# Expert weights of a sequence by a plain SyncE DMA, addressed by a register, in place of a GpSimd gather

### What does this kernel compute?

```python
h = relu(flat @ Wi.T + bi)
for l in range(2):
    shared = (einsum('nd,shd->snh', h, Ws[l]) + bs[l][:, None, :]).mean(axis=0)
    routed = zeros_like(h)
    for e in range(16):
        routed += where((route == e)[:, None], h @ Wr[l, e].T + br[l, e], 0.0)
    h = relu(shared + routed + h)
out = h @ Wo.T + bo
```

### Which lines change?

The gather of `expert_w` leaves GpSimd's program, and with it GpSimd's waits for `ffn_ps_ready` and for the stored table. SyncE reads the row number of the sequence from `index_all` into a register and copies 128 rows from there with one plain DMA; for sequence s+3 it does so ahead of the store of output s. The wait for the arrival moves from VectorE's first step of a front to TensorE's step 10 (the first matmul with the weights) and to ScalarE's step 10 (the first use of the bias). `RUN` is another name for `SEQS`; the hunks left out only put it in its place.

```diff
@@ -352,10 +353,26 @@
                 hold(sp, s)
                 sp.dma_start(out[bass.ds(s, 1), :, :].rearrange("a t d -> t (a d)"), out_sb[:, :]).then_inc(out_stored, 16)
 
-            with sp.Fori(0, SEQS) as s:
+            def expert(s, first=False):
+
+                if not first:
+                    sp.wait_ge(ffn_ps_ready, s)
+                    hold(sp, s)
+                row = sp.value_load(index_all[0:1, bass.ds(s, 1), 3:4], min_val=0, max_val=EXPERTS * 128)
+                sp.dma_start(expert_w[:, :], expert_table[bass.ds(row, 128), :]).then_inc(expert_arrived, 16)
+
+            sp.wait_ge(cur_ready, 1)
+            sp.wait_ge(experts_stored, 16)
+            expert(0, first=True)
+            expert(1)
+            expert(2)
+            with sp.Fori(0, RUN - 3) as i:
+                expert(i + 3)
+                store(i)
+            for s in range(RUN - 3, RUN):
                 store(s)
-            sp.wait_ge(out_stored, 16 * SEQS)
-            sp.wait_ge(experts_stored, 16)
+            sp.wait_ge(out_stored, 16 * RUN)
+            sp.wait_ge(expert_arrived, 16 * RUN)
 
 
         @block.gpsimd
...
@@ -370,11 +387,8 @@
                 if not first:
                     pool.wait_ge(emb_used, s)
                     hold(pool, s)
-                    pool.wait_ge(ffn_ps_ready, s)
-                    hold(pool, s)
                 for n, table in enumerate((emb2, emb3, emb4)):
                     gather(emb[:, n, :], table, index_cur[:, n:n + 1]).then_inc(emb_loaded, 16)
-                gather(expert_w[:, :], expert_table, index_cur[:, 3:4]).then_inc(expert_arrived, 16)
 
             def head_rows(s, h):
                 pool.wait_ge(index_ready, s * GATHERED + h + 1)
...
@@ -382,13 +396,12 @@
                 for k in range(TOP):
                     gather(rows[:, h, k, :], kv_table, row_index[:, h, k:k + 1]).then_inc(rows_loaded[h], 16)
 
-            pool.wait_ge(experts_stored, 16)
             token_rows(0, first=True)
             token_rows(1)
             for h in range(GATHERED):
                 head_rows(0, h)
             token_rows(2)
-            with pool.Fori(0, SEQS - 2) as i:
+            with pool.Fori(0, RUN - 2) as i:
                 for h in range(GATHERED):
                     pool.wait_ge(kv_done, i * GATHERED + h + 1)
                     hold(pool, i)
...
@@ -396,10 +409,9 @@
                     if h == GATHERED // 2 - 1:
                         token_rows(i + 3)
             for h in range(GATHERED):
-                pool.wait_ge(kv_done, (SEQS - 2) * GATHERED + h + 1)
-                head_rows(SEQS - 1, h)
-            pool.wait_ge(emb_loaded, 48 * (SEQS + 1))
-            pool.wait_ge(expert_arrived, 16 * (SEQS + 1))
+                pool.wait_ge(kv_done, (RUN - 2) * GATHERED + h + 1)
+                head_rows(RUN - 1, h)
+            pool.wait_ge(emb_loaded, 48 * (RUN + 1))
 
 
 
...
@@ -484,6 +496,9 @@
                     n = step - 9
                     act.wait_ge(hid_ps_ready, 3 * s + n + 1)
                     hold(act, s)
+                    if n == 1:
+                        act.wait_ge(expert_arrived, 16 * s + 16)
+                        hold(act, s)
                     bias = {} if n == 0 else {"bias": expert_w[:, 2 * HID + n - 1:2 * HID + n]}
                     nc.scalar.activation(hidT[:, n, :], front_b[:, 128 * n:128 * n + 128], ACT.Relu, **bias).then_inc(hid_ready, 1)
 
...
@@ -673,8 +688,6 @@
             def front(s, step):
                 if step == 0:
                     dve.wait_ge(emb_loaded, 48 * s + 48)
-                    hold(dve, s)
-                    dve.wait_ge(expert_arrived, 16 * s + 16)
                     hold(dve, s)
                     v.tensor_copy(index_cur[:, :], index_all[:, bass.ds(s + 1, 1), :].rearrange("p a c -> p (a c)")).then_inc(cur_ready, 1)
                     v.tensor_scalar(h0[:, :], emb[:, 0, :], C[:, C_GRAM:C_GRAM + 1], None, ALU.mult)
...
@@ -1078,6 +1091,9 @@
                     n = step - 10
                     pe.wait_ge(hid_ready, 3 * s + n + 1)
                     hold(pe, s)
+                    if n == 0:
+                        pe.wait_ge(expert_arrived, 16 * s + 16)
+                        hold(pe, s)
                     mm(front_b[:, 128 * (n + 1):128 * (n + 2)], expert_w[:, n * HID:(n + 1) * HID], hidT[:, n, :],
                        start=True, stop=True).then_inc(hid_ps_ready, 1)
                 elif step == 12:
```

More of the change, by code:

```diff
@@ L37 @@
 SEQS, TOK, DIM = 128, 128, 64
+RUN = SEQS
 GRAMS = (2, 3, 4)
@@ L624, in _ @@
                 dense(-1, t)
-            with act.Fori(0, SEQS - 2) as i:
+            with act.Fori(0, RUN - 2) as i:
                 for u in range(HEADS):
@@ L637, in _ @@
                     if u > 0 and step == 0:
[L638 to L642, removed]
+                        codes(RUN - 1, u)
+                    back(RUN - 2, u, step)
+                    dense(RUN - 2, u * STEPS + step)
+                    select(RUN - 1, u, step)
+                    unit_diagonals(RUN - 2, u, step)
             for u in range(HEADS):
                 for step in range(STEPS):
-                    back(SEQS - 1, u, step)
+                    back(RUN - 1, u, step)
                     if u * STEPS + step < GROUPS:
-                        dense(SEQS - 1, u * STEPS + step)
-                    unit_diagonals(SEQS - 1, u, step, last_seq=True)
+                        dense(RUN - 1, u * STEPS + step)
+                    unit_diagonals(RUN - 1, u, step, last_seq=True)
         @block.vector
@@ L1011, in _ @@
             body(0)
-            with dve.Fori(1, SEQS - 2) as i:
+            with dve.Fori(1, RUN - 2) as i:
                 body(i)
@@ L1015, in _ @@
                 for step in range(STEPS):
[L1016 to L1019, removed]
+                    select(RUN - 1, u, step)
+                    backs(RUN - 2, u, step)
+                    dense(RUN - 2, u * STEPS + step)
+            out_free(RUN - 2)
             carry()
@@ L1022, in _ @@
                 for step in range(STEPS):
-                    backs(SEQS - 1, u, step)
+                    backs(RUN - 1, u, step)
                     if u * STEPS + step < GROUPS:
-                        dense(SEQS - 1, u * STEPS + step)
-            out_free(SEQS - 1)
-            back_end(SEQS - 1)
+                        dense(RUN - 1, u * STEPS + step)
+            out_free(RUN - 1)
+            back_end(RUN - 1)
         @block.tensor
@@ L1256, in step_end @@
                     scores(s, u)
-                if t > 0 and (not isinstance(s, int) or s < SEQS - 1 or t <= GROUPS):
+                if t > 0 and (not isinstance(s, int) or s < RUN - 1 or t <= GROUPS):
                     dense_sum_before(s, t)
@@ L1301, in _ @@
             body(0)
-            with pe.Fori(1, SEQS - 2) as i:
+            with pe.Fori(1, RUN - 2) as i:
                 body(i)
@@ L1306, in _ @@
                     if u > 0 and step == 0:
[L1307 to L1310, removed]
+                        codes(RUN - 1, u)
+                    step_start(RUN - 2, u, step)
+                    dense_pairs(RUN - 2, u * STEPS + step)
+                    step_end(RUN - 2, u, step)
             for u in range(HEADS):
                 for step in range(STEPS):
-                    step_start(SEQS - 1, u, step)
+                    step_start(RUN - 1, u, step)
                     if u * STEPS + step < GROUPS:
-                        dense_pairs(SEQS - 1, u * STEPS + step)
-                    step_end(SEQS - 1, u, step)
-            back_end(SEQS - 1)
+                        dense_pairs(RUN - 1, u * STEPS + step)
+                    step_end(RUN - 1, u, step)
+            back_end(RUN - 1)
 def kernel(**inputs):
```

### What did one profiled run look like?

The page is one execution under the profiler, slowest core; times in us unless marked ns, Lnnn a source line. Parts: engine busy times, 40 slices in busy tenths (PEclk is TensorE's granted clock), DMA queues, the critical chain, the costliest instruction groups (busy, mean ns, idle before and its releaser), DMA issues.

```text
span 16550.9 us, 366769 instructions
## 1 busy us (share of the span) xinstructions
PE 13256.8 (80%) x86403; PEld 11400.2 (69%) x86403; DVE 12016.8 (73%) x57270; ACT 8651.5 (52%) x31873; POOL 12483.6 (75%) x12808
## 2 busy tenths in 40 slices
PE   4888888788877878888877878888878887787787
PEld 4776767677766766677766766766667676666676
DVE  5777777777777777777777777777777777777776
ACT  3555555555555555555555555555555555555554
POOL 4777777777777777777777777777777777777777
PEclk8887887888788888788888887888888888888888
DMA  2222222222222222222222222222222222222222
GB/s 63 52 52 52 52 52 52 52 52 52 52 52 52 52 52 52 52 52 52 52 52 52 52 52 52 52 52 52 52 52 52 52 52 52 52 52 52 52 52 51
DMA packets 439122, 866.30 MB, mean 52 GB/s; under 512 B 224984, under 2 KB 227900, under 8 KB 437196
## 3 DMA queue, kind: packets, MB, share of 16 engines
q0 software_dynamic: 411792, 835.85, 19.8%
q1 hardware_dynamic: 25660, 16.59, 0.4%
HBM read 845.17 MB, written 6.44 MB: 51 GB/s over the span
## 4 chain that ended last, share of the span: by engine, by line
POOL 70%; issue 24%; PE 3%; DVE 2%; POOLq 1%; DVEq 1%; DMA 0%; SPq 0%; ACT 0%; ACTq 0%
POOL rows L364 67%; POOL emb L364 2%; PE kv_ps L1199 1%; POOL expert_w L364 1%; PE pair_ps L1165 1%; PE dense_ps L1178 0%; DMA expert_w<-expert_table,index_cur 0%; DVE pair_weight L741 0%; POOLq L313 0%; PE turn_ps L1227 0%; PE turn_ps L1226 0%; POOLq L380 0%; DVE rest L760 0%; PE turn_ps L1243 0%; PE turn_ps L1239 0%
## 5 line engine op out<-in xcount | busy, mean ns | idle before, releaser
L364 POOL DMA_INDIRECT rows<-in_kv_table,row_index x12288 | 11994.8, 976 | 3819.2 <-issue 3738.2
L576 ACT ACTIVATE diag<-C,weight 128x128 f32<-128x128 f32 x12288 | 3889.8, 390 | 0.0
L565 ACT ACTIVATE pair_exp<-pair_ps 128x256 f32<-128x256 f32 x4096 | 1568.2, 383 | 3778.7 <-PE pair_ps L1168 3730.1
L1199 PE MATMUL kv_ps<-diag,rows 128*128 128x128 f32 x24576 | 3318.9, 294 | 26.5 <-DMA rows<-in_kv_table,row_index 26.5
L1178 PE MATMUL dense_ps<-pair_weight,table 128*128 128x128 f32 x16384 | 3173.1, 325 | 200.5 <-DVE pair_weight L741 188.6
L1199 PEld LDWEIGHTS kv_ps<-diag,rows 128*128 128x128 f32 x24576 | 3222.6, 212 | 27.1 <-issue 27.1
L1165 PE MATMUL pair_ps<-scoreT,sel_sb 128*128 128x128 f32 x16384 | 3220.8, 327 | 0.0
L1165 PEld LDWEIGHTS pair_ps<-scoreT,sel_sb 128*128 128x128 f32 x16384 | 2572.1, 223 | 346.9 <-issue 217.0
L1178 PEld LDWEIGHTS dense_ps<-pair_weight,table 128*128 128x128 f32 x16384 | 2614.4, 227 | 273.3 <-issue 251.8
L1239 PE MATMUL turn_ps<-b_probsT,v_rows 128*64 128x128 f32 x2048 | 496.9, 330 | 2064.8 <-DVE b_probsT L878 2064.7
L741 DVE SCALAR_TENSOR_TENSOR pair_weight<-pair_ps,pair_exp 128x256 f32<-128x256 f32 x4096 | 1728.2, 422 | 339.3 <-ACT pair_exp L565 279.2
(11 more groups left out here) (209 smaller groups left out, 20544.4 us busy)
## 6 DMA issues: line engine op xcount, KB each, us to landing
rows<-in_kv_table,row_index POOLq DMA_INDIRECT x12288
emb<-in_emb,index_cur POOLq DMA_INDIRECT x387, 2.4
out<-out_sb SPq DMA_DIRECT2D x128, 32.0 KB
expert_table<-rows SPq DMA_DIRECT2D x1, 2193.0 KB, 9.6
expert_w<-expert_table,index_cur POOLq DMA_INDIRECT x129
rows<-in_wr SPq DMA_DIRECT2D x1, 2048.0 KB, 8.2
sel_sb<-in_sel SPq DMA_DIRECT2D x1, 2048.0 KB, 12.7
key_no_f<-in_key_no SPq DMA_DIRECT2D x1, 512.0 KB, 8.2
```

The source lines that it names most:

```text
L364: return nc.gpsimd.indirect_dma_start(out=dst, out_offset=None, in_=table, in_offset=bass.IndirectOffsetOnAxis(ap=index, axis=0))
L565: nc.scalar.activation(pair_exp[:, t % 2, :], pair_ps[t % 2][:, 0:GROUP_COLS], ACT.Exp).then_inc(pair_exp_ready, 1)
L576: last = nc.scalar.activation(diag[:, h % 2, k, :], ident, ACT.Copy, scale=weight[:, h, k:k + 1])
L1199: last = mm(kv_ps[:, 128 * (h % 2):128 * (h % 2) + TOK], rows[:, h, k, :], diag[:, h % 2, k, :], start=(k == 0), stop=(k == TOP - 1))
```

### What were the times without the change?

| what | value |
|---|---|
| time, median of 3 runs (lowest to highest) | 16549.77 us (16548.1 to 16552.38) |
| span of the profiled execution | 16550.9 us |
| PE busy | 13256.8 us, 80% of the span |
| DVE busy | 12016.8 us, 73% |
| ACT busy | 8651.5 us, 52% |
| POOL busy, without its issue time | 12483.6 us, 75% |
| chain that ended last, by engine | POOL 70%, issue 24%, PE 3%, DVE 2% |
| DMA queues' share of 16 engines: gathers, plain transfers | 19.8%, 0.4% |
| issue to landing of the store of `expert_table` | 9.6 us |
| first matmul with `expert_w`, start | 75.4 us |

### What happened to the run time?

New time over old: 0.9859, so faster.

| | before | after |
|---|---|---|
| time, median (lowest to highest) | 16548.93 us (16546.74 to 16552.38) | 16315.78 us (16311.57 to 16318.95) |
| span of the profiled execution | 16550.9 us | 16315.0 us |
| chain that ended last: POOL, issue, PE, DVE | 70%, 24%, 3%, 2% | 70%, 23%, 3%, 2% |

The kernel takes 0.9859 of its former time, 95% interval [0.9845, 0.9873]: 233 us less.

The account below looks back on a forecast made before the run. The prediction took GpSimd's back-to-back gathers to bound the loop. From 16550 us it subtracted 160 us for the expert gathers and 15 us at the start, giving 16375 us, range 16330 to 16415 us.

Parts of the forecast that it names:

- One gather less, 160 us: GpSimd's gather train: the expert gather costs 1.25 us with its issue, 128 of them lie on the path, 160 us saved.
- The other engines can follow: VectorE, released about 1.25 us earlier per sequence, has 9.8 us of wait each; SyncE's transfer is asked a sequence ahead.
- The start, 15 us: Kernel start: the sequence begins while the expert table is stored, weights needed only at their first matmul; 15 us saved.
- some 80 us for these waits: GpSimd's waits for other engines in the whole run, put at only some 80 us beside its back-to-back gathers.
- The sum: Whole kernel: 16550 us less 160 for the gathers and 15 for the start gives 16375 us.
- The way to end slower, 356 us more: Plain transfers disturb GpSimd's row gathers, stretching 12288 by another 29 ns: about 16730 us; slower by over 0.2% given 0.03.

### Why the prediction missed its range

The main cause of the measured 233 us is the one that was forecast: GpSimd issues its gathers back to back, one in 1.25 us, and one of 100 per sequence is gone, which takes 161.4 us out of its program. Shorter waits at the start give 14.3 us. The other 60.6 us, which put the time below the range, came from the 12288 row gathers that stayed: they took 971 ns on average and not 976. Some 45 us of that are stretch, the time beyond 945 ns that a gather takes when it is caught in one of four VectorE products of two SBUF tiles. That the change moved those products to places where they catch less was luck: nothing in it aimed at them.

- **One gather less, 160 us: right.** The trace shows 161.4 us. A gather of the same size put back into the changed kernel, into an unused tile, cost 159.8 us of GpSimd's time.
- **The other engines can follow: right.** VectorE still waits at the start of the fronts, 992 us in 123 waits where it had 1239. SyncE's transfer lands 2.1 us after its issue, 3 us ahead of its first use and some 118 us ahead of the later ones.
- **The start, 15 us: right.** The first matmul with the weights came 15.7 us earlier, and GpSimd's waits for other engines fell by 14.3 us in all, from 155.7 us. The prediction's some 80 us for these waits counts the row gathers alone and leaves out 74.7 us ahead of embedding gathers; the sum does not use it.
- **The sum: it failed here.** It took every row gather at its mean of 976 ns, before and after, and used the excess of 29 ns over the 947 ns of the other gathers only as a price for ending slower. This excess was the largest thing free to move: 383 us of stretch in the kernel before. The row gathers came out at 971 ns, 60.6 us less, and the time fell below the range.
- **The way to end slower, 356 us more: it did not come.** It expected plain transfers to disturb the gathers and to stretch them as much again. With 128 more plain transfers the stretch fell from 383 to 338 us. With VectorE's products of two SBUF tiles replaced by reductions of one, a row gather took 944 ns, with the expert weights by plain transfer and with the expert gather still in GpSimd's queue alike. So neither kind of transfer stretches it.

What makes the stretch is shown: a gather that starts while VectorE runs one of the products ends about 0.8 us after the product does, and without the products 331 to 392 us of row-gather time are gone (11934.2 and 11994.8 us down to 11603.2). The Trainium skill, page "SBUF — State Buffer", section "Who interferes with whom", says that a VectorE instruction with two SBUF inputs contends with a GpSimd instruction that reads SBUF. These runs agree for gathers that take their indices from SBUF. The same section infers that such products leave descriptor generation alone; the gathers here were held up by as much as 0.9 us in the kernel before, and the measurement decides. Which step of a gather waits, no run shows.

What makes the stretch differ between the two kernels is the phase, the place of the gathers within the products. A front, VectorE's work on the next sequence, starts when the last gather of its data has landed. That was the expert gather, which VectorE saw land 2.75 us after its start; now it is an embedding gather, seen after 2.41 us (medians). With 0.09 us more gained on the way, the first product pair of a sequence begins 0.43 us earlier against the gathers. So it meets its gather 986 ns after its start and no longer 571 ns, and loses 172 ns and not 588, which is 53 us of the kernel's time; the other seven places of a sequence take back some 6 us net. That VectorE's timing alone can do this is shown from the other side: with GpSimd's program untouched and the first step of VectorE's fronts 0.75 us later, the kernel before took 42 us more, all of it in the row gathers. With the products out of both kernels the change gave 179.6 us, against 175 us forecast and 233 us with them.

Two things stay open. Forecasting the total from a phase did not work: a delay of VectorE's fronts meant to save 45 us in the kernel before cost 42, and one meant to cost 53 us in the changed kernel cost 9, since eight places in a sequence move at once and each delay is partly absorbed ahead of the next. And of the 60.6 us, about 45 are in stretched gathers; the other 15 are in the unstretched ones, which average 945.1 ns in the trace of the kernel before and 943.6 to 943.8 ns in all the others, three with the expert gather on GpSimd among them. So these 15 us do not come from taking the expert gather off GpSimd. They do not seem to be chance of the one trace of the unmodified kernel either: the kernel before with later fronts has 57 us more stretch and was only 42 us slower over nine runs against eighteen. What lengthens the unmodified kernel's gathers by 1.4 ns is not shown.

### What carries over to other kernels?

Where one engine issues back to back, price a removed instruction by its time plus the issue gap (0.95 and 0.30 us here), and then look at the spread of the instructions that stay: a mean above the usual time (976 against 944 ns here) is a loss with a cause of its own, and any change of timing can move it either way, so it belongs in the range. Find which instruction of another engine runs beside the long ones; here the four products cost 2 to 2.4% of the kernel, more than the 1.4% that the change brought. An experiment that takes such a loss out of both kernels measures the change itself.

### What was not expected of the hardware?

- An unhindered GpSimd gather of 128 rows takes 943 to 954 ns on average and about 0.30 us of issue whether a row has 256, 512 or 1032 bytes; its cost does not follow its size.
- A gather caught in a VectorE product of two SBUF tiles (0.99 to 1.23 us long) ends 0.81 to 0.82 us after it; a reduction of one tile of the same length beside it costs next to nothing (8 to 11 us of stretch left in a whole run, from 338 to 383).
- A wait of VectorE for something that has already landed is not free: a second one ahead of the front took 0.19 us.
- The plain DMA of 129 KB with its row number in a register takes SyncE 0.35 us to issue and lands in 1.9 to 2.3 us, where the gather of the same rows on GpSimd was seen by VectorE to land after 2.75 us.
